# Count-matrix sums of a four-layer graph kernel: two f32 parts in place of three bf16 parts, the counts turned into f32 by GpSimd

## The diff under test

The features are now split into two f32 parts: the upper, with the lower 12 mantissa bits masked off (`HIGH_BITS`), and the rest. Both are written as type float32r, a form of f32 whose matmul is meant to take a single pass. The counts become weights and the features the moving operand, both parts beside each other, and the two sums stand beside each other in PSUM as nodes by features. Because both operands must be f32, GpSimd copies each block's f16 counts into f32 slots, in four quarters of ten source blocks (`exact_counts`), with three slots; TensorE waits for each quarter (`counts_in`), GpSimd for a slot (`quarter_used`), and SyncE loads the next counts into two f16 buffers when a block's last quarter is converted.

```
+            def exact_counts(k):
+                n, q = k // QUARTERS, k % QUARTERS
+                if q == 0:
+                    pool.wait_ge(sem(f"chunk_in{n % 2}"), CHUNKS + 16 * (n // 2 + 1))
+                if k >= 3:
+                    pool.wait_ge(sem("quarter_used"), k - 2)
+                pool.tensor_copy(counts_slot(k).rearrange(...), pair_in(n)[...]).then_inc(sem("counts_in"), 1)
...
+            def quarter(conv, b, q):
+                width, u, n = CONVS[conv][0], b % 2, conv * BLOCKS + b
+                k = QUARTERS * n + q
+                if q == 0 and n >= 2:
+                    pe.wait_ge(sem("mean"), n - 1)
+                pe.wait_ge(sem("counts_in"), k + 1)
+                for e in range(PER_QUARTER):
+                    h = q * PER_QUARTER + e
...
+                    to = PS[:, u, 0:2 * width * P]
+                    ins = mm(to if conv == 1 else ..., slot[:, e * P:(e + 1) * P], conv_source(conv, h),
+                             start=h == 0, stop=h == BLOCKS - 1)
+                ins.then_inc(sem("quarter_used"), 1)
+            def turn_rows(conv, b):
+                pe.wait_ge(sem("mean"), n + 1)
...
+                for c in range(width):
+                    nc.tensor.transpose(PS[:, 2 + u, c * P:(c + 1) * P], mean_rows[:, c * P:(c + 1) * P], ident[:, :])
+                for c in range(width):
+                    for half in range(2):
+                        ins = mm(PS[:, 2 + u, (width + c) * P:...], source_chunk(conv, b, c, half), ident_exact[:, :], ...)
+                ins.then_inc(sem("rows_turned"), 1)
+            def conv_block(conv, b):
+                if b < BLOCKS:
+                    for q in range(QUARTERS - 1):
+                        quarter(conv, b, q)
+                if 1 <= b <= BLOCKS:
+                    turn_rows(conv, b - 1)
+                if b < BLOCKS:
+                    quarter(conv, b, QUARTERS - 1)
+                if b == 0:
+                    unit_sums(conv)
...
-                link(vec.tensor_tensor(v, PS[:, u, 0:width * P]..., more[...], ALU.add))
-                ins = vec.tensor_tensor(v, v, block_cols(MULTI, b)..., ALU.mult)
+                link(vec.tensor_tensor(v, PS[:, u, 0:F], more[:, u, 0:F], ALU.add))
+                if conv < 2:
+                    link(vec.tensor_tensor(v, v, PS[:, u, F:2 * F], ALU.add))
+                    vec.tensor_scalar(v, v, per_degree[:, b:b + 1], None, ALU.mult).then_inc(sem("mean"), 1)
+                else:
+                    vec.tensor_tensor(v, v, PS[:, u, F:2 * F], ALU.add).then_inc(sem("mean"), 1)
...
-                sp.wait_ge(sem("agg"), conv * BLOCKS + b + 1)
+                sp.wait_ge(sem("counts_in"), QUARTERS * (n + 1))
```

More of the change, by code:

```diff
@@ L297, in build @@
+        turned = ring_flat[:, 2560:3584].rearrange("p (u k n) -> p u k n", u=2, k=4)
+        more = ring_flat[:, 3584:4096].rearrange("p (u n) -> p u n", u=2)
+        unit_out = high_rows[0:SPAN, :]
         typ_rows, dst_rows = (v[0:RQ, 0:ROW].bitcast(I32) for v in (EWT, REL))
-        kind, same_on, same_back, chosen, run, edge_count = (SCR[0:RQ, ROW * k:ROW * (k + 1)] for k in range(6))
+        kind, same_on, same_back = (after_convs[0:RQ, ROW * k:ROW * (k + 1)] for k in range(3))
+        chosen, run = (ACC_A[0:RQ, 1, 3328 + ROW * k:3328 + ROW * (k + 1)] for k in range(2))
@@ L678, in _ @@
                 keep_x(g)
-            for v, name in ((typ_rows, "edge_type_8"), (dst_rows, "dst")):
-                load(v, a[name].rearrange("(q e) -> q e", q=RQ), "again_loaded")
             nu = unit_total(sp)
@@ L761, in _ @@
                     next_pairs(2, b)
+                    if b == 1:
+                        for v, name in ((typ_rows, "edge_type_8"), (dst_rows, "dst")):
+                            load(v, a[name].rearrange("(q e) -> q e", q=RQ), "rows_loaded")
                     next_more(2, b)
@@ L1904, in other_parts @@
[L1904 to L1912 removed]
+                dve.wait_ge(sem("rows_h"), g + 1)
@@ new lines, in split_rows @@
+            def split_rows(conv, b):
+                F, u, n = (HID, D)[conv], b % 2, conv * BLOCKS + b
+                dve.wait_ge(sem("rows"), n + 1)
+                if n:
+                    dve.wait_ge(sem("split"), n)
+                rows = PS[:, 6 + u, 0:F]
+                high, low = (ACC_exact[:, b * 2 * HID + HID * k:b * 2 * HID + HID * (k + 1)] if conv == 0 else XM_exact[:, k, b * P:(b + 1) * P] for k in range(2))
+                link(vec.tensor_scalar(high_bits[:, 0:F], rows.bitcast(I32), HIGH_BITS, None, ALU.bitwise_and))
+                vec.tensor_copy(high, high_rows[:, 0:F])
+                vec.tensor_tensor(low, rows, high_rows[:, 0:F], ALU.subtract).then_inc(sem("split"), 1)
@@ L2253, in _ @@
             sums(0, l1_dense)
+            pe.wait_ge(sem("handed"), HANDED["degrees_made"])
+            for b in range(BLOCKS):
+                ins = mm(PS[:, 4, b:b + 1], MULTI[0:1, b * P:(b + 1) * P], ones[0:1, 0:1], start=True, stop=True)
+            ins.then_inc(sem("turned"), 1)
             with pe.Fori(0, km) as k:
@@ L2463, in _ @@
             for b in range(BLOCKS + 2):
[L2464 to L2472 removed]
+                for q in range(QUARTERS):
+                    if b >= 2 and q == 2:
+                        third_hidden(b - 2)
+                    if b < BLOCKS:
+                        quarter(2, b, q)
                 if b == 0:
```

379 lines of the change are left out of this document (175 added, 204 removed).

## The program it belongs to

```
# layer 2 (SAGE), three convolutions 128 -> 256 -> 256 -> 128
agg_sum = segment_sum(h[src], dst);  deg = segment_sum(1, dst)
conv(h) = agg_sum / max(deg, 1) @ W_l.T + b_l + h @ W_r.T
h1 = relu(conv1(x));  h2 = relu(conv2(h1) + h1);  y = conv3(h2) + h2 @ W_proj.T
# layer 3 (RGCN), its mean is over edges of one node and one of 8 types
mean = segment_sum(h[src], dst * 8 + type) / max(count, 1)
out = sum_r mean[:, r] @ W[r] + h @ root + b
```

## Where the time went without the edit

| | |
|---|---|
| median of 3 runs | 6455.68 us (6455.66 to 6456.06) |
| the profiled execution | 6451.0 us, its span 6449.3 us |
| busy in the span | PE 4701.9, PEld 3764.7, DVE 2709.5, ACT 1134.6, POOL 3465.2 us |
| conv 0 | from 2515 us on, block 0's sums first |
| conv 1 | 2859 to 3539 us |
| conv 2 | 3539 to 3985 us, its last table products to about 4000 |
| layer 3's gathers | from 4006 us |

### Its profile

The page is one execution under the profiler, slowest core; times in us unless marked ns, Lnnn a source line. Parts: engine busy times, 40 slices in busy tenths (PEclk is TensorE's granted clock), DMA queues, the critical chain, the costliest instruction groups (busy, mean ns, idle before and its releaser), DMA issues.

```text
span 6449.3 us, 121003 instructions
## 1 busy us (share of the span) xinstructions
PE 4701.9 (73%) x38858; PEld 3764.7 (58%) x38858; DVE 2709.5 (42%) x8990; ACT 1134.6 (18%) x2151; POOL 3465.2 (54%) x3162
## 2 busy tenths in 40 slices
PE   2437777666666663999999998888888888844444
PEld 1325555444444443999999776666656666633333
DVE  6687777677777765333322111222211222222222
ACT  1622222222222221110000333111110000100000
POOL 2127777688888881000000001777757777667777
PEclk6567777666666666999999999888886666655555
DMA  4463333365665655542323666444444444422222
GB/s 136 129 188 92 94 92 92 90 101 98 103 100 99 103 102 175 174 151 90 100 90 98 213 238 207 143 155 156 155 144 125 130 130 130 123 61 59 59 59 58
DMA packets 608857, 780.88 MB, mean 121 GB/s; under 512 B 89922, under 2 KB 506922, under 8 KB 597722
## 3 DMA queue, kind: packets, MB, share of 16 engines
q1 hardware_dynamic: 371644, 437.53, 21.4%
q0 software_dynamic: 190720, 287.00, 20.1%
q10 hardware_dynamic: 46224, 52.61, 2.4%
HBM read 533.32 MB, written 243.79 MB: 120 GB/s over the span
## 4 chain that ended last, share of the span: by engine, by line
PE 38%; POOL 19%; issue 15%; DMA 14%; DVE 9%; DVEq 2%; ACT 2%; SPq 0%; POOLq 0%; ACTq 0%
POOL ring L864 18%; PE PS L2316 16%; PE PS L2201 6%; DMA ring<-tab_l3c,SRC 5%; PE PS L2237 3%; DMA part<-ring,cur 3%; PE PS L2175 3%; PE PS L2462 2%; PE PS L2258 2%; POOL part L883 2%; DVE ACC_B L1647 2%; DMA ring<-tab_l3a,SRC 2%; DMA ring<-tab_l3b,SRC 1%; DMA SCR<-hi_d 1%; DVE SCR L1741 1%
## 5 line engine op out<-in xcount | busy, mean ns | idle before, releaser
L2201 PE MATMUL PS<-QSEL,ring 128*128 128x64 f32 x7500 | 1457.7, 346 | 803.9 <-DMA ring<-tab_l3c,SRC 323.7
L2201 PEld LDWEIGHTS PS<-QSEL,ring 128*128 128x128 f32 x7500 | 1356.9, 257 | 1083.5 <-issue 515.2
L883 POOL DMA_INDIRECT part<-ring,cur x625 | 1000.3, 1600 | 229.5 <-issue 173.7
L864 POOL DMA_INDIRECT ring<-tab_l3a,SRC x625 | 601.6, 963 | 634.4 <-issue 619.8
L864 POOL DMA_INDIRECT ring<-tab_l,SRC x625 | 610.5, 977 | 420.2 <-PE PS L2203 237.1
L864 POOL DMA_INDIRECT ring<-tab_l3b,SRC x625 | 599.4, 959 | 231.2 <-issue 220.3
L864 POOL DMA_INDIRECT ring<-tab_l3c,SRC x625 | 594.4, 951 | 217.2 <-issue 179.1
L2175 PE MATMUL PS<-ACC_B 128*128 128x320 f16 x2568 | 592.5, 395 | 70.5 <-DVE ACC_B L1647 68.8
L2316 PE MATMUL PS<-ACC_A,X 128*128 128x128 f16 x6400 | 558.5, 221 | 67.6 <-DVE ring L1880 63.7
L902 POOL DMA_DIRECT2D more<-ring x3 | 2.9, 973 | 1122.4 <-ACT ring L1123 783.6
L2258 PE MATMUL PS<-SCR,SEL 128*32 128x128 f32 x1250 | 274.4, 401 | 415.9 <-DVE SCR L1722 415.9
(11 more groups left out here) (483 smaller groups left out, 6274.9 us busy)
## 6 DMA issues: line engine op xcount, KB each, us to landing
ACC_A<-pairs_d SPq DMA_DIRECT2D x120, 1280.0 KB
pairs_d<-ACC_B ACTq DMA_DIRECT2D x320, 160.0 KB
tab_l3a<-SCR SPq DMA_DIRECT2D x40, 1024.0 KB, 4.5
tab_l3b<-SCR SPq DMA_DIRECT2D x40, 1024.0 KB
SCR<-in_src SPq DMA_DIRECT2D x125, 320.0 KB, 3.6
tab_l3c<-SCR SPq DMA_DIRECT2D x40, 512.0 KB
SCR<-hi_d SPq DMA_DIRECT2D x125, 160.0 KB, 3.1
SCR<-part SPq DMA_DIRECT2D x50, 256.0 KB, 3.8
```

Of the source, the lines that this page charges most:

```text
L864: pool.indirect_dma_start(ring[:, slot, 0:width], None, tab[p][:, :], bass.IndirectOffsetOnAxis(SRC[:, t:t + 1], 0)).then_inc(sem(f"pair_i ...
L883: pool.indirect_dma_start(part_d[j][:, :], bass.IndirectOffsetOnAxis(cur[:, s:s + 1], 0), ring[:, s, 0:D], None, compute_op=ALU.add).then_ ...
L2201: ins = mm(PS[:, s, ch * QWIN:(ch + 1) * QWIN], ring[:, slot, ch * P:(ch + 1) * P], hot, start=e == 0 and ch == 0, stop=e == end, skip_gro ...
```

## A guess before measuring

TensorE was taken to bound the three graph layers; savings of 76, 176 and 84 us, less 7 for starts, gave -329 from the profiled 6451.0, and 4.7 more for timed runs gave 6127 us, range 6060 to 6330.

## Timing with the edit

The kernel now needs 4.1% less time.

The changed kernel takes **6190.97 us**, median of four runs (6187.7 to 6192.8), against 6455.67 of the kernel before; the ratio is 0.959 (0.957 to 0.961). It is faster, by 265 us where 329 had been forecast: 64 us over the predicted 6127, inside the range and 11 us past the end of the forecast's own range.

What follows compares the result with a forecast made beforehand.

Steps and rivals of the forecast that it cites:

- conv 0: First graph layer: 39 blocks from 8.04 to 6.1 us, TensorE's 5.87 raised for handshakes with GpSimd; 76 us saved.
- conv 1: Second graph layer: 40 blocks fall from 16.96 to 12.55 us on TensorE, 176 us saved.
- conv 2, blocks: Third graph layer: 40 blocks fall from 10.95 to 8.55 us on TensorE, before the edge-step charge.
- conv 2, edge steps: Per-edge counts moved between deviation and reciprocal on VectorE: hidden except for GpSimd's effect; 12 us charged, bounds 0 and 96.
- starts of the convs: First blocks of the layers: -5 us for row splitting, +4 for unit sums, +3 for the correction before the mean.
- degrees: Forty one-row TensorE products for the degrees: +5 us, at most 10 by 0.24 each.
- The matmul: TensorE's count matmuls: a single f32 pass takes 0.109 us for 256 columns and 0.216 for 512, hiding the weight load.
- Rival C: VectorE's edge steps and GpSimd's copies hinder each other in conv 2, which keeps no gain: 6211 us; chance 0.07.
- GpSimd's quarter: GpSimd's copy of 1,280 counts from f16 to f32 takes 1.40 us, 5.6 us a block.
- Rival A: One f32 column costs TensorE two cycles, so count matmuls are slower: 6795 us; chance 0.12.
- B: Rival: GpSimd's conversions bind, conv 0 from 1.45 us a quarter: 6203 us at 2.0, 6416 at 2.76; chance 0.20.
- D: Rival: single pass works, but TensorE's clock falls to 1.2 GHz in gaps: +280 us, 6410; chance 0.03.

Runs made afterwards that it cites:

- experiments 1 and 3: Changed kernel without VectorE's edge steps in conv 2: 6178.1 us; changed kernel with GpSimd converting half the counts in conv 2: 6180.4 us against 6202.2.
- experiment 6: Changed kernel with 128 columns in place of 256 in 38 of the 40 count matmuls of conv 0's blocks: 6176.9 us.
- experiment 5: Changed kernel with GpSimd converting each quarter of the counts twice, nothing left out: 6435.4 us, ratio 0.997 to the kernel before.

## Looking back

### Why the prediction came out as it did

The mechanism and the sign were right: TensorE bound the stage, one pass in place of three matmuls freed it, and neither GpSimd nor the loads took its place. Term by term, in us:

| term | forecast | measured | by |
|---|---|---|---|
| conv 0 | -76 | 39 x (8.04 - 6.22) = -71 | load issues |
| conv 1 | -176 | 40 x (16.96 - 13.07) = -156 | load issues |
| conv 2, blocks | -96 | 40 x (10.95 - 8.86) = -84 | load issues |
| conv 2, edge steps | +12 | +23 | experiments 1 and 3 |
| starts of the convs | +2 | +21 | the rest of the stage |
| degrees | +5 | 46.42 - 39.43 = +7 | last gather to first scatter |

The conv stage as a whole, from the first count matmul to the last, went from 1469.3 us to 1202.1, by 267; the four terms above the starts make -288, so the starts cost 21. The six terms make -260; the profiled spans differ by 261.4 (6449.3 to 6187.9). Where the forecast missed:

- *The matmul.* I took 0.109 and 0.216 us, close to the pure time of the columns at the full clock (0.107 and 0.213). Half of the 0.44 us that I read from the earlier trace rows is 0.221, so the 0.216 was already under my own row. Measured are 0.120 and 0.227: 0.011 too little, 40 times a block, 0.44 us. It is nearly all of the 0.52 that conv 1's block is over, and more than the 0.31 of conv 2; in conv 0 my allowance for handshakes, 0.23, took half of it in. In all the blocks cost 37 us more than forecast (5, 20 and 12). For conv 2 the sum used 8.55 where the working gives 8.52, 1 us. I had said that the load of weights "fits under 0.109"; experiment 6 shows 0.112 as the pace that halving the columns doesn't beat.
- *The edge steps.* The place was right (between the deviation and its reciprocal), the reason half right: "hidden, but for what GpSimd does to it". What GpSimd does is the whole of it. I charged 12, it was 23, of which 5 are the low clock behind three of the waits, which no term had. Rival C named this, and its sign is there: an odd step of 6.8 us (3507.94 to 3514.76), with TensorE waiting for ScalarE. But C priced it as the loss of all of conv 2's gain; only the eight odd steps among the first sixteen lose, each by two operations of 0.82 us that become 1.75.
- *The starts.* This step failed. I summed -5, +4 and +3 from durations at the full clock. The split of the rows gave 3 (first count matmul to the end of the tenth group, 21.3 us before and 18.0 now). The unit sums take 6.9, 11.0 and 6.7 us where they took 3.4, 6.3 and 3.4: +11.6 for my +4, since TensorE works through some of them at 1.2 GHz until the clock is granted again, which the earlier trace rows had shown with 0.69 in this very window. The wait for the first mean was 4.23 us in conv 0 for my 3, and 1.52 in conv 1 for my nothing. Not forecast at all was the wait for the unit's conversion (2.13, 2.13 and 7.19 us; in conv 2 its load was issued late, behind others), where the kernel before had one of 2.6. Single waits of the kernel before, of 1 to 2 us, are gone in return.
- *The degrees* were within their bound of 10 by luck: by 0.24 each the forty should take 10 us, and they took 17.2, but most of it was hidden.
- *GpSimd's quarter* was 10% too dear (1.40), which changed nothing, since it has cover either way (experiment 5).

Rival A is refuted by the spacing, B by quarters of 1.26 us and experiment 5, D by a granted clock of 1.00 in conv 0, conv 1 and the second half of conv 2. Its low clock does exist, at the starts (some 6 us in the unit sums, an estimate from their spacings) and behind three waits of conv 2 (5 us), and costs about 11 us where D had 280. The 64 us that are missing are mostly the matmul's 37 and the starts' 19, which no rival named; that the time still lies in the range is owed to the width that was kept for B and C.

### What to carry to other kernels

A matmul's price is the larger of its columns and what its weights take, and it is read best from a long even run: take the spacing of the nearest case, and where there is none allow a twentieth to a tenth over the bare columns (0.227 and 0.120 us here, against 0.213 and 0.107), rather than trusting a division by the clock. When work is put on GpSimd, look not only at its own time but at which long two-input VectorE operations it will meet, and whose release stands behind them in VectorE's queue; move that release ahead or the operations elsewhere. Even a wait of 2 us can be followed by the lower clock, as in three of eight here. For a stage that starts behind a gap, count its first microseconds at the lower clock, and give TensorE the work that is ready first.

### What the runs showed of the hardware

- A `float32r` matmul is one instruction in the trace, ordinary f32 two of 0.216 us for 256 columns: 0.120 against 0.43 us.
- 128 columns with 128 weight columns of f32 stand 0.112 us apart, 256 stand 0.120, 512 stand 0.227; 256 columns with 16 weight columns 0.113 at full clock. Why 512 takes 0.014 over its 0.213 stays open.
- GpSimd converts f16 to f32 at 1.26 us for 1,280 elements a partition and 0.72 for 640, with a rearranged layout. VectorE's two-input operation on 640 f32 grows from 0.82 to 1.75 us beside it.
- At conv 0's start TensorE, fed in groups of four matmuls with gaps of 0.2 to 1.6 us between, stayed at the granted clock 0.50 from 2525.8 to about 2550, and the first 22 unit matmuls behind them ran at that level.
- In conv 2 of the changed kernel, behind eight waits of 1.94 to 2.22 us, TensorE's granted clock fell to 0.50 in three blocks, for 3 to 4 us each, and stayed at 1.00 in five.
